# A gated recurrence on 8 cores: the order of the work in steps 2 to 62 made that of step 1

### What does this kernel compute?

```python
z = sigmoid(x_t @ W_z + h @ U_z + cond @ C_z + b_z)
r = sigmoid(x_t @ W_r + h @ U_r + cond @ C_r + b_r)
hh = tanh(x_t @ W + (r * h) @ U + cond @ C + b)
h = (1 - z) * h + z * hh          # 64 steps, one after the other
y = x + h                         # x: 128 sequences x 64 steps x 256
```

### Which lines change?

The loop of steps 2 to 62 takes the order that step 1 has. On TensorE, the products of h_lo with U_r come ahead of those of rh_hi, and those of rh_lo ahead of those of q_guess. On ScalarE, tanh for hh comes ahead of the sigmoid for r_guess. On VectorE, the scan for rh_lo comes ahead of q_guess, minus_s ahead of h_hi, and the scan for h_lo ahead of the next rh_hi. The last step's products of h_lo with U_r move ahead as well. The number and the sizes of the instructions stay as they are.

```diff
--- before.py
+++ after.py
@@ -250,9 +250,6 @@
 
         def h_hi_count(t):
 
-            return {0: 1, 1: 4}.get(t, 3 * t)
-
-        def minus_s_count(t):
             return 3 * t + 1
 
         def h_count(t):
@@ -510,15 +507,14 @@
                 todo, products = FILLERS.get(t, (0, []))
 
                 if t > 1:
+                    first_weights(u_hi, R)
+                    pe.wait_ge(h_lo_ready, t)
+                    times_u(t, R, u_hi, h_lo, last=True, loaded=True).then_inc(r_summed, 1)
                     pe.wait_ge(terms_ready, terms_count(t - 1))
                 first_weights(u_hi, H)
                 pe.wait_ge(rh_hi_ready, t)
                 times_u_framed(t, H, u_hi, "rh_hi", short_last=True, loaded=True).then_inc(hh_guess_summed, 1)
                 if t > 1:
-                    first_weights(u_hi, R)
-                    pe.wait_ge(h_lo_ready, t)
-                    times_u(t, R, u_hi, h_lo, last=True, loaded=True).then_inc(r_summed, 1)
-
                     pe.wait_ge(q_and_z_guess_ready, q_and_z_guess_count(t - 1))
                     times_u_h_lo(t, Z).then_inc(z_summed, 1)
                 project(todo, products[:2])
@@ -536,15 +532,11 @@
                     pe.wait_ge(r_guess_seeded, 1)
                 pe.wait_ge(s_guess_ready, t)
                 times_u_guess(t + 1, "s_guess")
-                if t > 1:
-                    estimate_r_with_q(t)
-
                 pe.wait_ge(z_ready, t + 1)
                 first_weights(u_hi, H)
                 pe.wait_ge(rh_lo_ready, t)
                 times_u(t, H, u_hi, rh_lo, last=True, loaded=True).then_inc(hh_summed, 1)
-                if t == 1:
-                    estimate_r_with_q(t)
+                estimate_r_with_q(t)
 
                 first_weights(u_hi, Z)
                 pe.wait_ge(h_made, h_hi_count(t))
@@ -672,12 +664,10 @@
                     nc.scalar.activation(z_state, z[:], ACT.Identity, scale=STATE).then_inc(z_state_ready, 1)
                 if t % GROUP == GROUP - 2 and t + GROUP < T:
                     seed_guess(t // GROUP + 1)
-                if 1 < t < T - 1:
-                    estimate_r(t)
 
                 act.wait_ge(hh_summed, t + 1)
                 nc.scalar.activation(hh, sums(t, H), ACT.Tanh, scale=back_h).then_inc(terms_ready, 1)
-                if t == 1:
+                if 0 < t < T - 1:
                     estimate_r(t)
                 if t == 0:
                     take_x_hi(1)
@@ -844,34 +834,28 @@
                     dve.wait_ge(z_ready, t + 1)
                     guessed_s(z[:], t).then_inc(s_guess_ready, 1)
                     kept(minus_s[:], z[:], t).then_inc(h_made, 1)
-                    low_of_rh(t)
                 else:
                     dve.wait_ge(h_made, h_count(t - 1))
                     guessed_s(z_guess[:], t).then_inc(s_guess_ready, 1)
+                low_of_rh(t)
                 dve.wait_ge(hh_guess_ready, t)
                 z_times(q_guess, hh_guess[:], z[:] if t == 1 else z_guess[:]).then_inc(q_guess_ready, 1)
                 if t > 1:
-                    low_of_rh(t)
-
+                    dve.wait_ge(z_ready, t + 1)
+                    kept(minus_s[:], z[:], t).then_inc(h_made, 1)
                 dve.wait_ge(q_guess_ready, t)
                 combine(h_hi, q_guess, s_guess, ALU.add).then_inc(h_made, 1)
-                if t > 1:
-                    dve.wait_ge(z_ready, t + 1)
-                    kept(minus_s[:], z[:], t).then_inc(h_made, 1)
 
                 if t not in MERGED:
                     output(slice(pending, t)).then_inc(y_ready, 1)
                     pending = t
 
-                dve.wait_ge(h_made, minus_s_count(t))
+                dve.wait_ge(h_made, h_hi_count(t))
                 combine(s_less_hi, minus_s[:], h_hi, ALU.subtract, scale=-1.0).then_inc(terms_ready, 1)
-                if t > 1:
-                    first_of_rh(t + 1)
 
                 dve.wait_ge(terms_ready, terms_count(t))
                 scan(scanned.rearrange("p kb two -> p (kb two)"), factors[:], terms[:]).then_inc(h_lo_ready, 1)
-                if t == 1:
-                    first_of_rh(t + 1)
+                first_of_rh(t + 1)
                 combine(q[:], z_state, hh, ALU.mult).then_inc(q_and_z_guess_ready, 1)
                 if t in X_LO_PIECES:
                     if X_LO_PIECES[t] % CHUNK == 0:
```

### What does the profiler show before the change?

The page is one execution under the profiler, slowest core; times in us unless marked ns, Lnnn a source line. Parts: engine busy times, 40 slices in busy tenths (PEclk is TensorE's granted clock), DMA queues, the critical chain, the costliest instruction groups (busy, mean ns, idle before and its releaser), DMA issues.

```text
span 128.6 us, 7318 instructions; the slowest of 8 cores (127.5 to 128.6 us)
## 1 busy us (share of the span) xinstructions
PE 122.1 (95%) x2980; PEld 109.2 (85%) x2980; DVE 115.1 (90%) x800; ACT 92.4 (72%) x487; POOL 3.1 (2%) x10
## 2 busy tenths in 40 slices
PE   7949999999999999999999999999999999999991
PEld 2437999999999999999999899999999888888880
DVE  0348989999999999999999999999999999999993
ACT  3008668897767888897777888967767777778761
POOL 8100000000000000000000000000000000000000
PEclk9999999999999999999999999999999999999998
DMA  4899600000000020000000010000000020000001
GB/s 121 148 303 289 206 5 3 8 5 0 5 5 3 5 85 7 3 8 5 0 5 5 23 66 8 0 5 5 3 5 5 0 87 5 5 5 5 36 30 26
DMA packets 2769, 4.95 MB, mean 39 GB/s; under 512 B 560, under 2 KB 688, under 8 KB 2736
## 3 DMA queue, kind: packets, MB, share of 16 engines
q1 hardware_dynamic: 2736, 4.49, 11.9%
HBM read 3.43 MB, written 1.06 MB: 35 GB/s over the span
## 4 chain that ended last, share of the span: by engine, by line
PE 64%; DVE 25%; DMA 5%; ACT 2%; issue 1%; SPq 1%; ACTq 0%
PE pre L431 19%; PE pre L384 17%; PE pre L356 12%; PE pre L370 5%; DVE frames L789 5%; DMA u_raw<-u 5%; DVE row L795 4%; PE hh_ps L409 4%; PE pre L397 4%; DVE rh_row L795 3%; PE r_ps L409 3%; DVE h_wide L789 2%; DVE frames L807 2%; DVE terms L789 2%; DVE minus_s L811 1%
## 5 line engine op out<-in xcount | busy, mean ns | idle before, releaser
L384 PE MATMUL pre<-frames,u_lo 128*128 128x48 f16 x693 | 43.6, 183 | 0.0
L384 PE MATMUL pre<-frames,u_hi 128*128 128x16 f16 (+1 forms) x631 | 41.1, 181 | 0.0
L384 PEld LDWEIGHTS pre<-frames,u_lo 128*128 128x128 f16 x693 | 31.0, 96 | 2.0
L384 PEld LDWEIGHTS pre<-frames,u_hi 128*128 128x128 f16 x631 | 29.2, 96 | 0.5
L352 PEld LDWEIGHTS <-u_hi 128*128 128x128 f16 x250 | 23.9, 96 | 0.7
L356 PE MATMUL pre<-frames,u_hi 128*128 128x48 f16 x125 | 23.1, 185 | 0.0
L583 ACT ACTIVATE hh_guess<-pre 128x32 f32<-128x32 f32 x62 | 12.3, 198 | 9.3 <-PE pre L384 7.0
L795 DVE TENSOR_TENSOR_SCAN rh_row<-h_wide,rh_terms 128x64 f16<-128x64 f32 x63 | 18.4, 292 | 0.1
L795 DVE TENSOR_TENSOR_SCAN row<-factors,terms 128x64 f16<-128x64 f32 x62 | 18.1, 291 | 0.3
L672 ACT ACTIVATE factors<-z 128x32 f32<-128x32 f32 x62 | 14.5, 234 | 1.9
L397 PE MATMUL pre<-row,u_hi 128*128 128x48 f16 (+1 forms) x252 | 15.4, 179 | 0.0
(11 more groups left out here) (81 smaller groups left out, 295.1 us busy)
## 6 DMA issues: line engine op xcount, KB each, us to landing
x_sb<-x_t SPq DMA_DIRECT2D x4, 256.0 KB, 8.0
u_raw<-u SPq DMA_DIRECT2D x3, 256.0 KB, 3.0
w_raw<-w SPq DMA_DIRECT2D x3, 256.0 KB, 7.8
out<-y_sb SPq DMA_DIRECT2D x3, 256.0 KB, 3.1
c_raw<-c SPq DMA_DIRECT2D x2, 256.0 KB, 7.7
c_z_row<-c_z SPq DMA_DIRECT2D x1, 275.0 KB, 6.3
out<-y_sb SPq DMA_DIRECT2D x1, 192.0 KB, 1.9
out<-y_sb SPq DMA_DIRECT2D x1, 48.0 KB, 1.5
```

Of the source, the lines that this page charges most:

```text
L384: mm = nc.tensor.matmul(out_wide, weights[:, g, k, m * P:(m + 1) * P], framed[name][:, k, part], start=False, stop=False, skip_group_check ...
```

### How fast was the old version?

| | before |
|---|---|
| time, median of 3 runs | 131.16 us (130.56 to 131.70) |
| the profiled execution's own time | 130.36 us |
| its span on the slowest core (core 3) | 128.6 us |
| spans of the 8 cores | 127.5 to 128.6 us |
| busy: PE, DVE, ACT | 122.1, 115.1, 92.4 us |
| granted TensorE clock, mean of a core | 0.995 to 1.000 |
| chain that ended last: PE, DVE, ACT | 64%, 25%, 2% |
| the two scans on VectorE | x63 and x62, 292 and 291 ns each |

### What was expected?

The prediction took a loop of waits through three engines as the bound: its pieces sum to 1.93 us a step, 0.215 more, 13.1 us over 61 steps, giving 144.3 us, range 141 to 147.5; slower by over 1%: chance 0.94.

### Did it help?

The edit cost 9.5% of the run time.

The changed kernel takes 143.53 us (median of 6 runs) against 131.12 us before (6 runs): ratio 1.0954, 95% interval 1.0915 to 1.0993. It is slower by 9.5%; the medians lie 12.4 us apart. One of the six runs of the changed kernel (146.71 us) was in a slower state, with one core at 144.8 us and a granted clock of 0.972, and the ratio leaves it out.

What follows compares the result with a forecast made beforehand.

Steps and rivals of the forecast that it cites:

- A loop of waits bounds the step, not an engine's throughput: Steps 2 to 62: a loop through TensorE, VectorE and ScalarE, not one engine's throughput, sets the step, 1.715 us before the change.
- The sum of 1.93 us from pieces of step 1 and of a late step: New loop per step: 0.89 + 0.43 + 0.28 + 0.10 + 0.23 us, 0.215 more than before, 13.1 us over 61 steps.
- Filler products and the seeding copies fit in the longer step's gaps: Filler products and seeding copies in the changed steps: claimed to fit in the gaps; filler in the way stood for 147.5 us.
- r gains only 0.10 to 0.2 us by it: r's products running ahead of rh_hi's: claimed gain 0.10 to 0.2 us, as r stays behind hh_guess; already in the sum.
- onto the one path that hands the state on: VectorE: both scans, starting their successor about 0.2 us later, go ahead of q_guess and the next rh_hi, onto the state's path.
- The strongest other way: Low products and tanh start much sooner, VectorE's queue alone sets about 1.70 us a step, about 131 us; within 1%: chance 0.04.

### Why was the prediction right in its time and partly wrong in its reasons?

**The main cause.** The steps of the changed kernel are paced by a loop of hand-overs: the scan of h_lo, the next rh_hi and its products, hh_guess, then r behind hh_guess in ScalarE's queue, the scan of rh_lo, the low products (those of rh_lo), tanh, and again the scan of h_lo. Before the change the estimates ran beside the exact path: in a late step hh_guess started 0.33 us after the scan of h_lo and r 0.63, so r did not wait for it. The change puts rh_hi behind the scan, hh_guess comes at 0.73, and r, whose products are summed in time for 0.63, stands behind it until 0.82. The scan of rh_lo moves from 0.86 to 1.05 and a late step from 1.72 to 1.91 us. With r put ahead of hh_guess on ScalarE and nothing else altered, r was back at 0.63, the step at 1.72 us and the kernel at 132.05 us, 0.9% above the kernel before instead of 9.5%. Step 1, whose order the change was to copy, has r ahead of hh_guess as well; this one piece of its order the change left out. The kernel before shows the slow step once: in step 2 rh_hi stands behind step 1's scan of h_lo and r behind hh_guess, and from that scan (19.67) to step 2's own (21.58) it took 1.91 us.

- **A loop of waits bounds the step, not an engine's throughput: right.** The same 7318 instructions took 12.4 us more, and TensorE still showed 94% busy. VectorE was not far from full, though: with r first, the two inputs of the scan of h_lo, tanh and the last result of VectorE's own queue, started at the same time, 1.49 us behind the scan before.
- **The sum of 1.93 us from pieces of step 1 and of a late step: right in a mean step, with two errors that cancel.** A late step took 1.91: the stretch from the scan of rh_lo to that of h_lo was 0.86 us and not the 0.89 of step 1, r came 0.09 and not 0.10 behind hh_guess, and rh_hi's product came 0.45 and not 0.43 behind the scan. The mean was 1.930, since 18 steps took longer, most of them 1.98. That the sum met the mean so closely is luck. 61 times (1.930 - 1.722) is 12.7 us; forecast 13.1, measured 12.4 between the medians (143.53 against a forecast of 144.3).
- **"Filler products and the seeding copies fit in the longer step's gaps": wrong for the filler products (those of x, with which TensorE fills its queue).** The copies did fit: step 17, with one of 0.38 us on ScalarE, took 1.91 us. In the 18 steps with a third filler product, this one delays r's products, which now come first, and those of rh_hi behind them; such a step takes about 0.07 us more. With rh_hi's products put first again in the changed kernel, and nothing else, those steps but one were back at 1.91 us and the kernel took 142.04 us.
- **"r gains only 0.10 to 0.2 us by it", by its products running ahead of rh_hi's: wrong.** With ScalarE's order as changed, r started at 0.82 us behind the scan with its products first and at 0.81 with them second. Products that finish early give nothing when the reader waits in a queue for something else.
- **Both scans, 0.2 us each, put "onto the one path that hands the state on" as the cause: the size was right, the reason was not.** Each scan's move alone made nearly all of it (142.50 us with the scan of h_lo and r's products moved, 142.81 with the scan of rh_lo, the low products and tanh moved, both against 130.81), so there were never two prices to add. And with both scans in their new places and r ahead of hh_guess on ScalarE, 1.2 us were left of 12.4. The sum had the decisive piece in it, r 0.10 behind hh_guess, but the text did not see that all hung on it.
- **The strongest other way, a step of about 1.70 us and 131 us if the waits fell away: not what this change does**, since hh_guess kept r waiting, but near what one more swap, r ahead of hh_guess, gave (1.72 us, 132.05 us).

The swap of r and hh_guess works only together with the order of the products: with rh_hi's products first again, r came at 0.81 in spite of its place, and the kernel took 142.01 us. The 1.2 us that are left with r first stand, in its trace, in 18 steps of which 16 take 1.79 or 1.80 us and two 1.76 and 1.87, among others of 1.71 to 1.73. In 16 of the 18 (not quite the same 16) a filler product stands just behind the scan of h_lo; in the other two (steps 17 and 33) fillers come before rh_lo's products, which start 1.28 us behind the scan instead of 1.20. No run removed the fillers, so that they are the cause here is read from the trace and not shown by an experiment.

### What carries over to other kernels?

Where several engines with queues in program order hand a loop to each other, follow one period as intervals between starts, and ask at each piece whether it waits for its data or for its neighbour in the queue. Reordering one engine can make the old order of another wrong: here the new order costs 9.5% with hh_guess ahead of r and 0.9% with r ahead. Each half of this change lost 12 us alone, by a loop of its own, and both together lost 12 us: half of such a change can't be costed as half of the loss. And where a few instructions at the edge of a loop already stand in the new order, their steps can be measured before anything is changed, as step 2 here with its 1.91 us.

### What did the runs show of the hardware?

- Where nothing stands in the way, hand-overs repeat to about 0.01 us in all kernels here: from the first of four small products to the ScalarE instruction that reads the sum 0.27 to 0.28 us, from r to the scan that reads it 0.23, from the scan to the first product that reads it 0.34 to 0.35 (0.40 with a filler product of 0.37 us in between).
- Two ScalarE instructions of 0.20 us start 0.08 to 0.10 us apart, also when the second has had its data for 0.19 us. The Trainium skill (ScalarE: Activation LUTs, What ACT_TABLE_LOAD costs) says that back-to-back ACTIVATEs overlap by about 93 ns; in this trace they overlap by a little more, 0.11 us (hh_guess at 129.01 for 0.20 us, r at 129.10).
- The busy time of VectorE rose from 115.1 to 119.4 us with the same 800 instructions, as those that follow each other less closely overlap less. From 40 to 120 us of the span it was busy 77.65 us before and 71.99 after.
